# Linear attention: the six expert rows of a token summed on VectorE by one reduction, in place of four additions on GpSimd

## The diff under test

GpSimd's four additions and their semaphores go. VectorE gets, at the end of its body, one `tensor_reduce` of 100 x 3072 elements to 100 x 512, which reads the six rows of a token through a rearranged view (the summed axis is innermost, with a stride of 256 elements), and one addition of the result to `acc`. The result has one new buffer, `six_sum`. The load of the next rows waits for `added` as before, which VectorE now raises.

```diff
+        six_sum = s.sb("six_sum", [T, 2, D])
...
-                def add_halves(b):
-                    k = b[1] % 2
-                    pool.wait_ge(rows_loaded[k], loads_of(b, 1))
-                    nc.gpsimd.tensor_tensor(rows[:, k, :, 0:3, :], rows[:, k, :, 0:3, :], rows[:, k, :, 3:6, :], ALU.add).then_inc(halved, 1)
-
-                def add_rows(b):
-                    k = b[1] % 2
-                    pool.wait_ge(halved, at(b, 1, 1))
-                    pool.wait_ge(xz_loaded[k], loads_of(b, 1))
-                    nc.gpsimd.tensor_tensor(acc[:, k], acc[:, k], rows[:, k, :, 2, :], ALU.add).then_inc(third_ready, 1)
-                    nc.gpsimd.tensor_tensor(rows[:, k, :, 0, :], rows[:, k, :, 0, :], rows[:, k, :, 1, :], ALU.add).then_inc(sixth_ready, 1)
-                    pool.wait_ge(third_ready, at(b, 1, 1))
-                    pool.wait_ge(sixth_ready, at(b, 1, 1))
-                    nc.gpsimd.tensor_tensor(acc[:, k], acc[:, k], rows[:, k, :, 0, :], ALU.add).then_inc(added, 1)
...
-                    if has(3):
-                        add_halves(later(b, 3))
-                        add_rows(later(b, 3))
...
+                def sum_six(b):
+                    k = b[1] % 2
+                    dve.wait_ge(rows_loaded[k], loads_of(b, 1))
+                    dve.wait_ge(added, at(later(b, -1), 1, 1))
+                    nc.vector.tensor_reduce(six_sum[:], rows[:, k].rearrange("t two e d -> t two d e"), axis=AXIS_X, op=ALU.add).then_inc(six_summed, 1)
+
+                def add_six(b):
+                    k = b[1] % 2
+                    dve.wait_ge(six_summed, at(b, 1, 1))
+                    dve.wait_ge(xz_loaded[k], loads_of(b, 1))
+                    nc.vector.tensor_tensor(acc[:, k], acc[:, k], six_sum[:], ALU.add).then_inc(added, 1)
...
                     if has(1):
                         first_weights(later(b, 1))
                         bias_values(later(b, 1))
+                    if has(3):
+                        sum_six(later(b, 3))
+                        add_six(later(b, 3))
```

More of the change, by code:

```diff
@@ L1552, in linear_attention @@
         xz_loaded, rows_loaded, stored = ([s.sem(f"{n}{k}") for k in range(2)] for n in ("xz_loaded", "rows_loaded", "stored"))
-        halved, sixth_ready, third_ready, added = (s.sem(n) for n in ("halved", "sixth_ready", "third_ready", "added"))
+        six_summed, added = s.sem("six_summed"), s.sem("added")
         stats_ready, mv_ready, var_ready, rstd_ready = (s.sem(n) for n in ("stats_ready", "mv_ready", "var_ready", "rstd_ready"))
@@ L1625, in _ @@
                     pool.sem_inc(sem, LEAD - 2)
-                for sem in (halved, sixth_ready, third_ready, added):
-                    pool.sem_inc(sem, LEAD)
                 nc.gpsimd.memset(ones[:], 1.0).then_inc(ones_set, 1)
@@ L1937, in _ @@
                                  (inv_ready, 1), (wt2_ready, 1), (clip_ready, 1), (rec_ready, 1), (comp_ready, 1), (vc_ready, 1),
-                                 (kv_ready, 1), (g_ready, 1), (y_ready, 1), (r_ready, 1)):
+                                 (kv_ready, 1), (g_ready, 1), (y_ready, 1), (r_ready, 1), (six_summed, 1), (added, 1)):
                     dve.sem_inc(sem, per * LEAD)
```

## What the kernel has to compute

```python
# mixture of experts of layer 0: each token gets the weighted outputs of its TOPK = 6 experts
y = sum over the 6 chosen experts of weight * expert(x)
x = layernorm(x + shared_expert(x) + y)
# then layer 1, linear attention with flow normalisation (16 heads of 16), all of it on this x:
q, k = sigmoid(x Wq + bq), sigmoid(x Wk + bk);  v = x Wv + bv
...
x = layernorm(x + attention(q, k, v) Wo + bo)
```

## Baseline

| | us |
|---|---|
| median of three runs (lowest to highest) | 2528.19 (2519.48 to 2531.6) |
| the profiled execution's own time | 2533.45 |
| its span in the profile | 2531.7 |
| first issue of the stage (load of `la_rows`) | 1180.0 |
| last `invert` of the stage (L1975) starts | 1477.9 |
| GpSimd, the halves added (L1638), x16 | 3.43 each |
| GpSimd, each of the three other additions (L1644, L1645, L1648), x16 | 1.27 each |

### Its profile

How to read it: one execution, slowest core, us unless ns; L and a number is a source line. 1 busy time by engine, 2 the same in 40 slices (tenths; PEclk the granted TensorE clock), 3 DMA queues, 4 the chain that set the end, 5 groups by cost and what they waited for, 6 DMA issues and landing times. The chain is left out here.

```text
span 2531.7 us, 57577 instructions
## 1 busy us (share of the span) xinstructions
PE 2139.7 (85%) x20310; PEld 1624.3 (64%) x20310; DVE 1486.7 (59%) x3389; ACT 972.7 (38%) x1945; POOL 971.1 (38%) x951
## 2 busy tenths in 40 slices
PE   6999996999987894994999966999999999994575
PEld 4666664787867883773888854666666666662333
DVE  1444441323236773442355644899999999964898
ACT  1444442333331110442343421444444444441897
POOL 0111112131313774333645401555555555551334
PEclk9999997999988996997788876999999999996555
DMA  2010105444412213984333202000110111001111
GB/s 64 28 29 29 29 25 189 176 151 171 162 62 79 52 53 99 302 279 121 108 90 89 62 20 71 24 31 31 32 32 23 31 32 32 25 11 55 50 58 44
DMA packets 155047, 193.09 MB, mean 76 GB/s; under 512 B 28357, under 2 KB 141256, under 8 KB 154967
## 3 DMA queue, kind: packets, MB, share of 16 engines
q1 hardware_dynamic: 144695, 189.42, 23.7%
q0 software_dynamic: 10272, 2.62, 0.5%
HBM read 141.14 MB, written 77.51 MB: 86 GB/s over the span
## 5 line engine op out<-in xcount | busy, mean ns | idle before, releaser
L2471 ACT ACTIVATE xa_prob<-xa_A 121x1600 f32<-121x1600 f32 x96 | 144.4, 1504 | 304.7 <-PE xa_A L2351 304.7
L2541 POOL TENSOR_TENSOR xa_prob<-xa_prob,xa_exp_bias 121x1600 f32<-121x1600 f32 x64 | 228.5, 3570 | 41.5 <-ACT xa_prob L2471 41.5
L2641 DVE TENSOR_REDUCE xa_kq<-xa_A 100x4 f32<-100x1444 f32 x128 | 211.6, 1653 | 21.6 <-PE xa_A L2324 21.3
L1149 POOL DMA_INDIRECT slot_rows<-rt_x_again,rt_slot_u x150 | 151.0, 1007 | 73.0 <-issue 67.5
L2621 DVE TENSOR_SCALAR xa_rows_n<-xa_rows_t,xa_mv,xa_rstd 121x256 f32<-121x256 f32 x128 | 142.4, 1172 | 2.4 <-POOL xa_rstd L2558 2.4
L2351 PEld LDWEIGHTS xa_A<-xa_q2T,xa_kqT 17*121 17x121 f32 x3072 | 93.9, 185 | 56.8 <-DVE xa_kq L2641 36.3
L883 DVE TENSOR_REDUCE xs_smax<-xs_B 100x8 f32<-100x360 f32 x32 | 17.0, 532 | 190.0 <-PE xs_B L779 190.0
L2324 PE MATMUL xa_A<-xa_kqT 16*100 16x361 f32 x1024 | 113.8, 513 | 10.0 <-ACT xa_prob L2471 6.8
L2351 PE MATMUL xa_A<-xa_q2T,xa_kqT 17*121 17x100 f32 x3072 | 109.3, 280 | 13.7 <-DVE xa_kq L2641 12.9
L568 DVE TENSOR_REDUCE sa_kq<-sa_A 100x16 f32<-100x1600 f32 x32 | 58.4, 1826 | 104.9 <-PE sa_A L329 104.9
L2563 POOL TENSOR_TENSOR xa_o_rstd<-xa_o_var,xa_power 100x1 f32<-100x1 f32 x32 | 17.9, 558 | 251.8 <-DVE xa_o_var L2681 251.8
(11 more groups left out here) (346 smaller groups left out, 5523.5 us busy)
## 6 DMA issues: line engine op xcount, KB each, us to landing
ex_w<-in_w13T SPq DMA_DIRECT2D x64, 352.0 KB
contrib<-xs_zero SPq DMA_DIRECT2D x25, 768.0 KB
la_rows<-contrib SPq DMA_DIRECT2D x16, 1200.0 KB
xs_ctxT<-in_ctxT SPq DMA_DIRECT2D x32, 512.0 KB
xa_rows_t<-in_ctx SPq DMA_DIRECT2D x96, 121.0 KB
ex_w<-in_w2T SPq DMA_DIRECT2D x64, 176.0 KB
slot_rows<-xs_zero SPq DMA_DIRECT2D x16, 544.0 KB
ex_x_t<-slot_rows SPq DMA_DIRECT2D x64, 136.0 KB, 3.1
```

Source lines behind the costliest of these rows:

```text
L1149: nc.gpsimd.indirect_dma_start(slot_rows, bass.IndirectOffsetOnAxis(slot_u[:, k, n:n + 1], 0), x_again[:, k, :], None, bounds_check=SLOTS ...
L2471: nc.scalar.activation(prob[:, n, :].rearrange("p (h a) -> p h a", h=HPG), A[:ROWS, :, 0:G * T], ACT.Exp, scale=EXP_SCALE).then_inc(exp_re ...
L2541: nc.gpsimd.tensor_tensor(chunk, chunk, exp_bias[:, n, :].unsqueeze(1).to_broadcast([ROWS, HEADS, T]), ALU.mult).then_inc(biased, 1)
L2641: nc.vector.tensor_reduce(kq[:T, k, NCH, 4 * j:4 * j + 4, DH:DH + 1].rearrange("p h o -> p (h o)"), A[:T, :, 0:src_len], axis=AXIS_X, op=A ...
```

## A guess before measuring

The prediction took a loop through TensorE as the bound. Thirteen periods at 4.7 us of hold-up, plus about 1 us in the first, made about 62 us (36 with a cheap reduction): 2589 us, range 2558 to 2606.

## On the chip

Run time went up by 3.6%.

The changed kernel takes 2619.09 us (median of 8 runs, 2612.42 to 2620.89) against 2528.51 us for the kernel before (8 runs): a ratio of 1.036, with a 95% interval from 1.034 to 1.037. It is 90.6 us slower. The profiled execution took 2613.69 us, its span is 2611.9 us.

A forecast was written before the change was run, and what follows sets the result against it.

The forecast's parts named there:

- The direction and the mechanism of the hold-up: VectorE's new work before the reciprocal, less its free time there, delays TensorE's weighted sums; slower by over 0.5%: chance 0.94.
- GpSimd's freed 7.2 us a period: Steady state: GpSimd's additions run three periods ahead, so removing them frees about 7.2 us that nobody waits for.
- the time that VectorE had free there: Between biased values and reciprocal on VectorE: only about 1.35 us free, the gap less the gain's 0.19.
- The price of the reduction: VectorE's reduction of 3072 elements a partition: 5.35 us at 1.7 ns each, likelier than 3.35 at the adjacent rate.
- The size of the hold-up: Each period, ahead of the reciprocal: 5.35 + 0.69 - 1.35 = 4.7 us, paid in full by thirteen periods.
- The clock: TensorE's granted clock, 0.81 over a period: a longer pause may stretch half-clock parts by up to 1 us a period.
- one period of 18.3 us: The loop through TensorE: a steady period of 18.30 us, with TensorE busy for 17.91 and granted clock 0.81.
- The ramp: Before the steady periods: VectorE waits for GpSimd's chain of 7.4 us; the shorter sum gives back a few us.
- the first period: The period before the thirteen that pay in full: it pays about 1 us.

## Looking back

### Why the prediction was wrong

The main cause of the slowdown is that VectorE's new work, the reduction and its addition, stands as one unbroken block of 6.1 us a period in a loop through TensorE, and TensorE's weighted sums wait for the reciprocal (`invert`) behind it. The wait went from nothing to 3.9 us in each period. With the same sum on VectorE in four parts at four places of its period, the 13 periods up to the fourteenth reciprocal took 229.5 us against 307.1 with the block and 230.3 before the change. (In that run the halving of a bias column also stood earlier; with that move alone the 13 periods took 308.4 us.)

Point by point, with the change's stage counted from its first load to its last reciprocal (93.1 us longer by the two traces; the medians of the whole kernel differ by 90.6):

- The direction and the mechanism of the hold-up held: GpSimd's freed 7.2 us a period brought nothing, and the hold-up was foreseen as the new work less the time that VectorE had free there.
- The price of the reduction held. A stride in the summed axis was taken to cost 1.7 ns an element, after the one reduction of the kernel that has one; the forecast was 5.35 us, and it took 5.40. Where the reduction was cut in four, 768 elements took 1.465 us, which puts the slope at (5399 - 1465) / 2304 = 1.71 ns and the fixed part at 0.15 us.
- The size of the hold-up held: 4.7 us a period were forecast, and the reciprocal comes 4.5 us later behind the biased values, the last work of VectorE's period ahead of the new block (6.76 us after their start, and 2.24 before). Thirteen of them are 59 us.
- The clock was mis-sized; this is the step that failed most. It was left out of the sum and put at up to 1 us a period. What the hold-up leaves of the 13 periods' growth, 76.8 - 59 = 18 us or 1.4 us each, goes to it, and 4.3 us more in the last two, where the changed kernel went on at 19.4 and 18.3 us and the kernel before at 18.3 and 15.0. The error was in reading one period of 18.3 us, with a clock of 0.81, as the steady state. The next one has 15.5 us and 1.00; the two sorts mostly take turns, and the mean over 13 is 17.7 us. What the gap could take away was the whole fast period. (The split is along the loop; TensorE's own rows show 48.3 us more without work and 28.6 us more of busy time for the same work.) With matmuls whose result nobody reads put into TensorE's gap, the clock over the 13 periods went from 0.72 to 0.98, and the time fell by 36 us to 2583.15, though the filling held the weighted sums up by another 1.6 us in most periods and by 3.3 in three.
- The start was wrong in sign. The ramp was to give back a few us, which the sum does not take off, and the first period was to cost about 1. From the stage's first load to its first reciprocal the changed kernel took 12.0 us more (46.3 against 34.3). GpSimd's chain of additions was indeed longer than VectorE's block (7.2 us against 6.1), but VectorE also had to halve the bias column for ScalarE. In its program order that came to stand behind the second unit's sum, and so behind that sum's load. With the halving alone moved ahead, the start fell from 46.3 to 38.4 us. The other 4.1 us go with the block in front of the first reciprocal, which came 4.7 us later behind the first biased values; 1 us had been put down for it.

So 59 + 18 + 4 + 12 = 93 us stand where 62 were forecast, and the two terms that failed are the clock (22 us, none in the sum) and the start (12 us, 1 in the sum). The rest of the kernel is the same code before and after, but its time is not the same from one trace to the next: outside of this stretch the trace of the kernel before has 2233.8 us, that of the changed kernel 2220.8, and those of six further edits of the changed kernel 2222.1 to 2232.5, with no relation to the edit. The spans of the two traces therefore differ by 80 us and not by 93, and that 93 comes so near to the medians' 90.6 is in part luck.

Two pages of the Trainium skill bear on this. The Trainium skill's "TensorE: Matmul & The Clock Gate", section "Part 1: The HAM clock gate (the "warmup" mystery)", says that a gate passes either all or half of the array's clock pulses, according to how busy the array has lately been. The traces agree: with a gap of 3.9 us the output projection behind it took 3.62 us for its eight instructions, and with the gap filled 1.89; the kernel before, with no such gap, shows both durations in different periods. The Trainium skill's "SBUF — State Buffer", section "Door 1: The DMA port swizzle (why `[64,N]` ≈ `[32,N]`)", says that memory is reached in lines of 16 bytes and that leaving the line at each access costs extra. The summed axis here steps by 1024 bytes, and the trace agrees in direction: 1.71 ns an element against 1.04 for adjacent ones (983 ns for 800 elements and 253 for 96). How much of that is the line was not isolated here.

### What to carry to other kernels

An engine's idle time adds up over the period, but a new instruction meets only the idle time of its own place: set its length against the single waits around it, and if it is longer than each of them, cut it into parts for several waits. When a block is moved instead, find the next thing that the waiting engine will ask for, at the speed it will then have. Before calling one period steady, look at the next one, and read an engine's start-up instructions in program order, since whatever is put ahead of them delays all who wait for them.

### What the runs showed of the hardware

- The granted clock of TensorE can take turns with the period of a kernel: 1.00 over 15.5 us, 0.81 over 18.3 us, and again, as in the kernel before. With GpSimd's four additions put on VectorE as they were, TensorE had a gap of 2.0 us a period, and the turns were gone: from the fifth period on every one had 0.83, and 20.4 to 20.7 us. They came back in the stage's last two periods, where no sum is left: 18.2 us at 0.81 and 15.0 us at 1.00.
- A VectorE addition with two operands from SBUF can stand still while GpSimd adds. In the kernel before, the lower of these two, of 512 columns, took 2.68 us beside the upper one on GpSimd:

```profile
1400.20 3.43 POOL L1638 TENSOR_TENSOR la_rows<-la_rows 100x1536 f32<-100x1536 f32 x1
...
1401.50 2.68 DVE L1969 TENSOR_TENSOR la_x_bo<-la_x,la_bo 100x512 f32<-100x512 f32 x1
```

  It ended at 1404.18, 0.55 us behind the end of the GpSimd addition of 1536 columns that ran from 1400.20 to 1403.63. The mean of that VectorE addition over 16 fell from 1267 to 691 ns when GpSimd's additions were gone. Nothing waited for it, so that gain shows nowhere in the time.
